# Second chunk of the model width with its high and low parts in the two halves of the partitions, in both expert stages

## What was changed

The second chunk of the weights is loaded twice, into partitions 0 to 63 and 64 to 127, in place of rows and zeros. The input's second chunk is transposed with its 64 columns twice, so the same rows lie in both halves. The high part of the weights keeps both halves; their low part has zeros in the lower half. In the input's rounded tile, the lower half of the second chunk is overwritten with the low part. One matmul of 128 rows then gives high x high and high x low of this chunk.

```diff
--- before.py
+++ after.py
@@ -1894,13 +1894,13 @@
         sets = 2 if moe else 1
         w1, w2 = sb("w1", [P, sets * n, 2 * F]), sb("w2", [P, sets * n, FC * D])
         b1, b2 = sb("b1", [P, sets * n, FC]), sb("b2", [P, sets * n, D])
-        xh, xn = sb("xh", [P, T, D]), sb("xn", [P, 2, S])
+        xh, xn = sb("xh", [P, T, 2 * P]), sb("xn", [P, 2, S])
         hid = sb("hid", [P, 2, FC, S])
         yb = sb("yb", [P, T, D])
         wg, bg, iota = sb("wg", [P, 2, n]), sb("bg", [P, n]), sb("iota", [P, MOE_E])
         lg, eq, m, hot = sb("lg", [P, T, n]), sb("eq", [P, T, n]), sb("m", [P, T]), sb("hot", [P, T, n])
         w1_hi, w1_lo = sb("w1_hi", [P, sets * n, 2 * F], F32R), sb("w1_lo", [P, sets * n, 2 * F], F32R)
-        x_hi, x_lo = sb("x_hi", [P, 2, S], F32R), sb("x_lo", [P, 2, S], F32R)
+        x_hi, x_lo = sb("x_hi", [P, 2, S], F32R), sb("x_lo", [P, S], F32R)
         w_rounded, w_split, x_split = sem("w_rounded"), sem("w_split"), sem("x_split")
         marks = sb("marks", [P, 3])
         loaded = [sem(f"loaded{j}") for j in range(sets * n)]
@@ -1913,7 +1913,7 @@
         FREE = 2
         block = ctx.enter_context(nc.Block())
         ident = cst["ident"]
-        LOADS = 64
+        LOADS = 96
 
         def wait_weights(eng, b, s, j):
 
@@ -1933,7 +1933,11 @@
         @block.sync
         def _(sp):
             def fetch(j, e):
-                for d, s in ((w1, wd["w1"]), (w2, wd["w2"]), (b1, wd["b1"]), (b2, wd["b2"])):
+                part = wd["w1"][bass.ds(e, 1)].rearrange("a p n -> (a p) n")
+                sp.dma_start(w1[:, j, 0:F], part[:, 0:F]).then_inc(loaded[j], 16)
+                sp.dma_start(w1[0:D2, j, F:2 * F], part[0:D2, F:2 * F]).then_inc(loaded[j], 16)
+                sp.dma_start(w1[D2:P, j, F:2 * F], part[0:D2, F:2 * F]).then_inc(loaded[j], 16)
+                for d, s in ((w2, wd["w2"]), (b1, wd["b1"]), (b2, wd["b2"])):
                     sp.dma_start(d[:, j, :], s[bass.ds(e, 1)].rearrange("a p n -> (a p) n")).then_inc(loaded[j], 16)
 
             if moe:
@@ -1964,9 +1968,8 @@
         @block.gpsimd
         def _(pool):
 
-            for n_pad, pad in enumerate((xn, x_hi.bitcast(F32), x_lo.bitcast(F32))):
-                nc.gpsimd.memset(pad[D2:P, 1, :], 0.0).then_inc(padded, 1)
-                pool.wait_ge(padded, n_pad + 1)
+            nc.gpsimd.memset(w1_lo[D2:P, :, F:2 * F].bitcast(F32), 0.0).then_inc(padded, 1)
+            pool.wait_ge(padded, 1)
             for k, freed in enumerate((h_read, y_used, acc_ready)):
                 nc.gpsimd.memset(marks[:, k:k + 1], 0.0).then_inc(freed, FREE)
 
@@ -1978,8 +1981,8 @@
 
                 pe.wait_ge(xhat_ready, b + 1)
                 for t in range(T):
-                    for c, k in KC:
-                        last = tr(ps[0:k, 7, c * S + t * P:c * S + (t + 1) * P], xh[:, t, c * P:c * P + k], ident[:, :])
+                    for c in range(2):
+                        last = tr(ps[:, 7, c * S + t * P:c * S + (t + 1) * P], xh[:, t, c * P:(c + 1) * P], ident[:, :])
                 last.then_inc(xT_done, 1)
 
             def logits(b):
@@ -2001,10 +2004,11 @@
                           for w_ in (w1_hi, w1_lo))
                 for q in range(FC):
                     pe.wait_ge(h_read, (b * n + j) * FC + q + 1)
-                    for c, k in FULL:
-                        for n_pass, (w, xp) in enumerate(((hi, x_hi), (hi, x_lo), (lo, x_hi))):
-                            last = mm(ps[:, q % 2, 0:S], w[0:k, c, q * P:(q + 1) * P], xp[0:k, c, :],
-                                      start=(c == 0 and n_pass == 0), stop=(c == 1 and n_pass == 2))
+                    products = ((hi, 0, x_hi[:, 0, :]), (hi, 0, x_lo[:, :]), (lo, 0, x_hi[:, 0, :]),
+                                (hi, 1, x_hi[:, 1, :]), (lo, 1, x_hi[:, 1, :]))
+                    for n_pass, (w, c, xp) in enumerate(products):
+                        last = mm(ps[:, q % 2, 0:S], w[:, c, q * P:(q + 1) * P], xp, start=(n_pass == 0),
+                                  stop=(n_pass == 4))
                     last.then_inc(h_done, 1)
 
             def down(b, s, j):
@@ -2032,7 +2036,7 @@
                         up(b + 1, (s + 1) % sets, 0)
                     down(b, s, j)
 
-            pe.wait_ge(padded, 3)
+            pe.wait_ge(padded, 1)
             if not moe:
                 pe.wait_ge(gate_loaded, 48)
             input_t(0)
@@ -2047,9 +2051,9 @@
 
             def input_copied(b):
                 act.wait_ge(xT_done, b + 1)
-                for c, k in KC:
-                    go(xn[0:k, c, :], ps[0:k, 7, c * S:(c + 1) * S], ACT.Copy).then_inc(xn_ready, 1)
-                    go(x_hi[0:k, c, :], ps[0:k, 7, c * S:(c + 1) * S], ACT.Copy).then_inc(xn_ready, 1)
+                for c in range(2):
+                    go(xn[:, c, :], ps[:, 7, c * S:(c + 1) * S], ACT.Copy).then_inc(xn_ready, 1)
+                    go(x_hi[:, c, :], ps[:, 7, c * S:(c + 1) * S], ACT.Copy).then_inc(xn_ready, 1)
 
             def hidden(b, s, j):
                 wait_weights(act, b, s, j)
@@ -2074,14 +2078,15 @@
 
             def input_kept(b):
 
-                v.tensor_copy(xh[:, :, :], x[:, bass.ds(b * T, T), :]).then_inc(xhat_ready, 1)
+                v.tensor_copy(xh[:, :, 0:D], x[:, bass.ds(b * T, T), :])
+                v.tensor_copy(xh[:, :, D:2 * P], x[:, bass.ds(b * T, T), P:D]).then_inc(xhat_ready, 1)
 
             def input_split(b):
 
                 dve.wait_ge(xn_ready, 4 * b + 4)
-                for c, k in KC:
-                    last = v.tensor_tensor(x_lo[0:k, c, :], xn[0:k, c, :], x_hi[0:k, c, :], ALU.subtract)
-                last.then_inc(x_split, 1)
+                v.tensor_tensor(x_lo[:, :], xn[:, 0, :], x_hi[:, 0, :], ALU.subtract)
+                v.tensor_tensor(x_hi[D2:P, 1, :], xn[D2:P, 1, :], x_hi[D2:P, 1, :],
+                                ALU.subtract).then_inc(x_split, 1)
 
             def weights_split(b, s, j):
 
@@ -2089,7 +2094,9 @@
                 at = (s * n if moe else 0) + j
                 v.tensor_copy(w1_hi[:, at, :], w1[:, at, :]).then_inc(w_rounded, 1)
                 dve.wait_ge(w_rounded, b * n + j + 1 if moe else j + 1)
-                v.tensor_tensor(w1_lo[:, at, :], w1[:, at, :], w1_hi[:, at, :], ALU.subtract).then_inc(w_split, 1)
+                v.tensor_tensor(w1_lo[0:D2, at, F:2 * F], w1[0:D2, at, F:2 * F], w1_hi[0:D2, at, F:2 * F], ALU.subtract)
+                v.tensor_tensor(w1_lo[:, at, 0:F], w1[:, at, 0:F], w1_hi[:, at, 0:F],
+                                ALU.subtract).then_inc(w_split, 1)
 
             def gates(b, link):
```

## The computation

```python
# first expert stage: 8 experts, the two best for each sequence
gate = softmax(mean(x @ r_w + r_b, axis=1))
vals, idx = top_k(gate, 2)
hmid = gelu_tanh(x @ fc_w[e] + fc_b[e])          # 192 -> 768
out += vals[e] * (hmid @ proj_w[e] + proj_b[e])  # 768 -> 192

# second expert stage: all 4 experts, each token keeps that of its largest logit
top = argmax(x @ Wg + bg)
h = gelu(x @ W1[e] + b1[e])
out = sum_e onehot(top)[e] * (h @ W2[e] + b2[e])
```

## Where the time went without the edit

| what | before |
|---|---|
| time, median of 3 runs | 2816.77 us (2814.27 to 2822.4) |
| the profiled execution: its time / its span | 2809.36 us / 2807.5 us |
| mean granted TensorE clock | 0.912 |
| busy TensorE / VectorE / ScalarE / GpSimd | 82% / 59% / 53% / 21% |
| up-projection of the second expert stage (L2006), first to last start | 2516.8 to 2790.0 us |
| the same of the first expert stage | 2098.2 to 2231.8 us |

### Profiler output for the unedited kernel

The page is one execution under the profiler, slowest core; times in us unless marked ns, Lnnn a source line. Parts: engine busy times, 40 slices in busy tenths (PEclk is TensorE's granted clock), DMA queues, the critical chain, the costliest instruction groups (busy, mean ns, idle before and its releaser), DMA issues. The chain is left out here.

```text
span 2807.5 us, 60308 instructions
## 1 busy us (share of the span) xinstructions
PE 2298.9 (82%) x17688; PEld 1829.2 (65%) x17688; DVE 1666.9 (59%) x4528; ACT 1482.6 (53%) x3068; POOL 581.2 (21%) x2121
## 2 busy tenths in 40 slices
PE   1798628999999999999999999947459927759998
PEld 0576415777777777777777777734349815549998
DVE  2566356778787787777877778632234456552221
ACT  0354205777777777777777777714114304433332
POOL 2012221323333233432334324210000011000000
PEclk9899857999999999999999999979659958979999
DMA  5431035545555455554555545200124324420000
GB/s 96 97 77 31 1 75 92 106 91 115 105 102 105 91 119 103 102 105 90 118 105 102 105 90 105 48 12 20 32 84 149 109 51 102 93 86 1 0 0 23
DMA packets 257860, 220.25 MB, mean 78 GB/s; under 512 B 75696, under 2 KB 248752, under 8 KB 257712
## 3 DMA queue, kind: packets, MB, share of 16 engines
q1 hardware_dynamic: 251952, 217.07, 36.9%
q0 software_dynamic: 768, 1.57, 0.5%
q10 hardware_dynamic: 4992, 0.02, 0.1%
HBM read 150.53 MB, written 68.03 MB: 78 GB/s over the span
## 5 line engine op out<-in xcount | busy, mean ns | idle before, releaser
L1033 DVE TENSOR_REDUCE vit_mx<-vit_ps 128x4 f32<-128x1024 f32 x384 | 467.4, 1217 | 27.9 <-PE vit_ps L556 26.0
L838 ACT ACTIVATE vit_pt<-vit_ps 128x512 f32<-128x512 f32 x768 | 416.9, 595 | 102.9 <-PE vit_ps L577 100.4
L669 PE MATMUL vit_ps<-vit_w,vit_hid 128*128 128x192 f32 x1536 | 293.4, 335 | 0.6 <-ACT vit_hid L868 0.6
L669 PEld LDWEIGHTS vit_ps<-vit_w,vit_hid 128*128 128x128 f32 x1536 | 244.7, 190 | 22.5 <-issue 12.5
L556 PE MATMUL vit_ps<-vit_ks,vit_qs 48*128 48x256 f32 x1536 | 197.3, 336 | 48.1 <-DVE vit_mx L1033 31.9
L81 POOL TENSOR_TENSOR vit_rt<-vit_rt 128x2 f32<-128x2 f32 x384 | 75.0, 195 | 781.1 <-DVE vit_rt L973 761.1
L868 ACT ACTIVATE vit_hid<-vit_ps,vit_b 128x256 f32<-128x256 f32 x384 | 176.3, 476 | 111.3 <-PE vit_ps L657 102.3
L556 PEld LDWEIGHTS vit_ps<-vit_ks,vit_qs 48*128 48x128 f32 x1536 | 117.3, 189 | 151.1 <-DVE vit_mx L1033 79.7
L595 PE MATMUL vit_ps<-vit_pt,vit_va 128*32 128x256 f32 x3072 | 211.2, 393 | 0.7 <-ACT vit_pt L838 0.3
L577 PE MATMUL vit_ps<-vit_qs,vit_ks 64*128 64x256 f32 x1536 | 177.3, 300 | 1.4 <-ACT vit_pt L838 1.4
L2060 ACT ACTIVATE ex_hid<-ex_ps,ex_b 128x256 f32<-128x256 f32 x192 | 91.2, 475 | 152.0 <-PE ex_ps L2006 152.0
(11 more groups left out here) (389 smaller groups left out, 5517.5 us busy)
## 6 DMA issues: line engine op xcount, KB each, us to landing
query_key_parts<-vit_cq SPq DMA_DIRECT2D x128, 384.0 KB, 3.0
vit_qs<-query_key_parts SPq DMA_DIRECT2D x384, 96.0 KB, 3.3
vit_ks<-query_key_parts SPq DMA_DIRECT2D x384, 96.0 KB, 4.4
moe_w<-in_moe_w_dram SPq DMA_DIRECT2D x16, 768.0 KB, 4.4
moe_w<-in_moe_w_dram SPq DMA_DIRECT2D x16, 576.0 KB, 5.0
tok_qs<-query_key_parts SPq DMA_DIRECT2D x48, 96.0 KB, 3.0
tok_ks<-query_key_parts SPq DMA_DIRECT2D x48, 96.0 KB, 3.3
vit_w<-in_vit_w_dram SPq DMA_DIRECT2D x8, 576.0 KB, 3.8
```

The costliest lines, as they stand in the source:

```text
L669: last = mm(ps[:, 5, t * D:(t + 1) * D], hid[:, m, t * P:(t + 1) * P], w2[:, m, :], start=(m == 0), stop=(m == FC - 1))
L838: go(pt[:, hd, :, :].rearrange("p t s -> p (t s)"), ps[:, 3 + a, :], ACT.Exp, scale=SCALE).then_inc(p_ready, 1)
L1033: v.tensor_reduce(mx[:, p // HALF, p % HALF, :], ps[:, 0:2, :].rearrange("p a (t s) -> p (a t) s", t=T), AX.X, ALU.max).then_inc(mx_done, 1)
```

## A guess before measuring

The prediction took TensorE to bound the stages, tied to ScalarE by two PSUM banks. Its sum was 2816.8 - 22.6 (rounds) + 1.5 (additions) = 2795.7 us, predicted as 2796 us, range 2785 to 2807.

## Measured

Faster: a run takes 0.5% less time than it did.

The kernel is faster, by half a per cent: median 2802.35 us (2791.27 to 2813.01, 14 runs) against 2816.99 us before (2809.73 to 2824.32, 14 runs), ratio 0.995 with a 95% interval of 0.9935 to 0.9965. That is 14 us less, with an interval of 10 to 18 us. The forecast was 2796 us, range 2785 to 2807.

What follows compares the result with a forecast made beforehand.

Steps and rivals of the forecast that it cites:

- TensorE bounds the stages: Expert stages: TensorE is the bound, busy for all 100 us from 2600 to 2700 us at granted clock 1.00.
- The ceiling is 288 x 0.12 = 35 us: Up-projections of both expert stages: 288 matmuls less, starts 0.12 us apart, so at most 35 us saved.
- only 0.47 us of a round's 0.72 come through: Six-block up-projection round: two PSUM banks tie TensorE to ScalarE, so it falls from 4.64 to 4.17 us.
- 16 + 32 rounds, 22.6 us: Both expert stages: 0.47 us saved in each of 32 + 16 rounds, 22.6 us in all.
- Two more transfers for each expert at equal bytes: Starts of both expert stages: first weights may be delayed by 1 to 2 us together.
- where 1.5 stood: Forecast sum: 1.5 us added to the time, beside 1 to 2 us expected for delayed first weights.
- The extra copy on VectorE: VectorE: an extra copy of 64 columns for each sequence, claimed to lie off TensorE's path.
- The strongest way to the other side: Both stages, roughly 400 us: new gaps cut TensorE's clock to 0.90, adding 40 us, about 2836 us; slower had chance 0.03.

## Looking back

### Why the prediction was right, and which term was too small

The forecast was 2796 us, range 2785 to 2807, and 2802.35 us were measured. The main cause of the outcome: 288 of the up-projections' 1728 matmuls in the two expert stages are gone, and the up-projection of a round, six hidden blocks, fell from 4.64 to 4.16 us. The kernel before with this one pass (one matmul of six for each hidden block) left out and nothing else changed took 22.6 us less (ratio 0.9917, 0.9897 to 0.9936). The whole change brought 14 us (ratio 0.995, 0.9935 to 0.9965): a part of the gain is given back where the two stages start.

- *TensorE bounds the stages, as it is busy for all 100 us from 2600 to 2700 us.* Held for the kernel before. After the change it is bound in part by its waits for ScalarE, which that busy share does not show: it is still 100%, with 691 matmuls in place of 723.
- *The ceiling is 288 x 0.12 = 35 us, but with two PSUM banks only 0.47 us of a round's 0.72 come through.* Held to 0.01 us. With five passes a block's matmuls take 0.60 us, and TensorE finds the bank (the part of PSUM that the block's sums go to) not yet read: from a block's last matmul to the first of the block after next 0.85 us pass, 0.32 until ScalarE starts, about 0.48 for its activation, and the rest until TensorE goes on. Before, the block between filled this almost exactly (0.84 us); with five passes it fills 0.72. After, the weight loads wait for ScalarE 64 times in the second stage, twice a round. With a third bank the round fell to 3.72 us and the time to 0.9873 of before (0.9852 to 0.9895); the kernel of before with a third bank has a round of 4.44 us in place of 4.64, so there the pass is worth its whole 0.72 us. The Trainium skill, "Perfetto Trace Analysis", section "Matmuls", says that independent groups should rotate through different PSUM banks so that ScalarE's reading of one overlaps the matmuls of the next. The traces agree, and show that two banks covered all but 0.20 us a round with groups of 0.72 us and all but 0.44 us with groups of 0.60.
- *16 + 32 rounds, 22.6 us.* Held: from the first to the last down-projection, behind the first two rounds of each stage, the stages lost 6.5 + 14.3 = 20.8 us in 14 + 30 rounds (20.7 us by 0.47 each); the pass alone took 22.8 us from the two stages as a whole.
- *Two more transfers for each expert at equal bytes can cost 1 to 2 us at the two starts together.* This is the term that was too small, and the prediction took it from no row. The first up-projections start 12.3 and 13.7 us after the stages' first transfers instead of 9.0 and 10.5, and by the first down-projection, which comes behind two shortened rounds in each stage, 2.3 + 1.3 us are left of it; with the 4 x 0.47 = 1.9 us of those rounds that is 5.5 us where 1.5 stood. With the first weights fetched by one transfer again (which leaves the second chunk's high x low product out of the result) the stages are 5.1 us shorter. The cost is not the length of the rows: one transfer of 6144-byte rows and two of 3072-byte rows, all to 128 partitions, both had the weights of an expert ready every 4.0 us, against 5.4 us when the second of them was replaced by two that reach 64 partitions each and read the same rows. The forecast counted bytes and transfers, not what each transfer reaches. No run parts the number of partitions from the rows being read twice and from the third transfer. The Trainium skill, "SBUF — State Buffer", section "Door 1: The DMA port swizzle", says that partitions 0 to 63 lie on 8 of the 16 ports by which transfers enter SBUF, and 64 to 127 on the other 8. That fits the 244 GB/s here against 343 GB/s with 128 partitions, at DMA engines over 90% busy in both, but no trace here shows the ports.
- *The extra copy on VectorE lies off TensorE's path.* Held, to 0.2 and 0.7 us: with the copy and GpSimd's zero fill left in and only the transfers changed back, the first up-projections started at 9.2 and 11.2 us.
- *The strongest way to the other side, a clock of 0.90 through the stages for 40 us.* Did not happen; the granted clock was 1.00 from 2600 to 2700 us, before and after, and its mean over the two whole stages was 0.95 and 0.97 before, 0.94 and 0.97 after.

The sum with the measured terms is 2816.8 - 22.6 + 5.5 = 2799.7 us, against 2802.35 measured; by the traces the stages are 17.2 us shorter, and the measured interval is 10 to 18 us. The 3 us between are inside that interval. The untouched rest of the program may hold them: the stretch between the two stages took 277.4 us in the trace after the change and 266.8 before, and 270 us or more in the traces of all five kernels with this pass gone, against 267 and 265 in the two that have it. No run shows whether that comes from the change; the cause of the 3 us stays open.

### What to carry to other kernels

Before a pass is taken out of a loop in which two buffers alternate between two engines, add up that loop (last write to start of the reader, the reader, back to the writer) and compare it with what the other buffer's work covers: here 0.85 us against 0.72, so only two thirds of the pass came through, and a third bank gave the rest back and more. Do not read this from the busy share: it was 100% with and without the waits. Where a tile is filled in halves of the partitions by two transfers, do not price the loads by bytes alone, at every place where work waits for the first of them: at equal bytes an expert's weights took 5.4 us here in place of 4.0. And where one stage changes, compare that stage's length in the traces: an untouched one differed by 10 us between the traces of before and after.

### What was not expected of the hardware

Two transfers of 192 KB to 64 partitions each, both reading the same rows, among 1.4 MB an expert, took the rate of the whole stream from 343 to 244 GB/s, while the share of time that the DMA engines count as busy stayed at 91% to 93%. So a DMA engine that counts as busy need not move data at the rate it can.

VectorE's copy at the start of the first stage took 2.83 us instead of 0.48. GpSimd's memset of 64 x 3072 elements ran at the same time; the timeline of the changed kernel:

```profile
2092.51 2.65 POOL L1971 MEMSET moe_w_lo<- 64x3072 f32 x1 [37.76 <-POOLq L51]
2092.55 2.83 DVE L2081 COPY moe_xh<-x_stream 128x384 f32<-128x384 f32 x1 [0.79 <-PEq L51]
```

In the second stage the same memset ended before the copy began, and the copy took 0.36 us. The Trainium skill, "SBUF — State Buffer", section "SBUF: two separate sides", says that VectorE, in an operation in a two-port mode, and GpSimd share a pair of ports, which the one that starts first holds for its whole instruction. The memset starts 0.04 us ahead of the copy, and the copy ends 0.22 us behind it (2095.38 against 2095.16), which agrees. It cost little here, as the weights came later: with copy and memset left in and the weights fetched by one transfer, the first up-projection started 9.2 us after the first transfer, against 9.0 before.
